# Causal masks added by VectorE in two attention stages, and a seam between two stages taken tile by tile

## The chip, the core and the metric

The kernel runs on one core of a Trainium2 chip, as one program of five engines: TensorE (PE, with its weight loads as PEld), VectorE (DVE), ScalarE (ACT), GpSimd (POOL) and SyncE (SP), which issues DMAs. The metric is the device time of one execution in microseconds (us), the median of several.

## What is computed

Two transformer layers on x of 4 batches x 512 rows x 256 columns, in float32. Four stages matter here, in this order:

- latent-key attention (16 heads, causal): scores of 512 queries against 512 keys in a latent space; where a key lies after its query the score is taken out before the softmax;
- cosine attention (16 heads, not causal) with a feed-forward part, whose result goes through an output product, a layer norm and a sum into x;
- a gated linear recurrence over the rows;
- after a workspace stage, LoRA attention (16 heads of 16 columns, causal): again a masked softmax.

```python
scores = jnp.einsum('bshd,bthd->bhst', qf, kf) * SCALE
mask = jnp.tril(jnp.ones((s, s), bool))
scores = jnp.where(mask[None, None], scores, jnp.finfo(scores.dtype).min)
p = jax.nn.softmax(scores, axis=-1)
```

A workspace stage of the same kind ends the kernel.

## The kernel before

The queues of each engine are written out by hand, with semaphores between them. A tile is 128 rows (P); 512 rows (S) are four tiles (TI). Only blocks on or under the diagonal are computed, so a head has four row tiles `qi` of (qi+1)*128 keys. A mask is needed only in the last 128 columns of each of them, the corner.

**Latent-key stage** (`mla_attention`). 32 periods, one for each of 4 batches x 8 pairs of heads; period n has heads j = 0 and 1. The scores of one head lie in three PSUM banks of 512 columns: `qi` 3 in bank 0, 2 and 0 in bank 1, 1 in bank 2. TensorE's order in a period: `scores(n, 0)`, `spread_sums(n-1)` (L824), `project(n+1, 1)` (L766), `scores(n, 1)`, `attend(n-1)` (L836), `project(n+1, 0)`, `turn_probs` of both heads (L810), and pieces of other work. `scores` begins with three bf16 products of the identity and the mask (L789), which write the corners, and adds the score products to them (L798); each row tile but the first is split in two products, one for the plain part and one for the corner. A float32 product is two passes, so two MATMUL records. VectorE's order: `maxima(n, 0)` (four reductions, L539), `rope_queries(n+1)` (L530, L531), `maxima(n, 1)`, `normalise(n-1)`, `copy_turned`, and then whatever rows of the next batch or of the next stage need. ScalarE takes the exponents of head 0 (L685), then copies the spread sums (`rb`, L678), which `attend(n-1)` waits for, then the exponents of head 1.

**Cosine seam.** At the end of a batch TensorE turns the outputs and multiplies them by `cos_wout` (L1540), two half products for each row tile, n = 0 to 7. For all four tiles at once VectorE then takes the layer norm statistics (L71, L74, L76), GpSimd a power (L1334), VectorE scales (L1212), multiplies by `gout` (L1218) and adds to x (L1221). After the last batch the block of instructions ends: all engines meet, GpSimd clears the semaphores not cleared before, all meet again, and the recurrence begins with a product that repeats values (`repeat(0)`, L2093) and two that make gates (L2030). VectorE's first scan step (L1750, L1757) waits for the repeat.

**LoRA stage.** 16 groups of four heads. In a group `it` TensorE runs six units u: the scores of two heads of the next group (L3237, banks 0, 1 or 4, 5 for even or odd u) beside the turned scores of the two other heads of this group (L3244, banks 2, 3 or 6, 7). The bf16 mask products (L3210) are issued for an even unit behind its scores and for the odd one ahead of them. VectorE's `maxima` (L2997) reduces each unit: 2 x 512 columns for units 0 and 1, 2 x 384 for 2 and 3, 2 x 256 and 2 x 128 for 4 and 5. The scores of unit u+2 wait for the maxima of unit u, because they take its banks. Behind the six units come the group's pieces: `out` (L3190, bank 0, which waits for the maxima of unit 4), `turn` q and k (L3163), in some groups one more (L3142, L3202 or L2950), then `shift` (L3170), which reads the maxima of all six units, then `attend` (L3183) and others. The units of the next group wait for what these made.

```python
for piece in LORA_OPENING:
    fill(piece)
for it in range(-1, LAST + 1):
    for u in range(LORA_UNITS):
        products(it, u)
    for piece in lora_pieces(it):
        fill(piece)
```

Of the kernel before, what the change touches and what calls it, by code (L numbers as in the profile page):

```python
# [14 lines left out]
P = 128  # L15
# [358 lines left out]
def mla_attention(nc, g, w):  # L374


    with ExitStack() as ctx:
# [64 lines left out]
        with nc.Block() as block:  # L442
# [15 lines left out]
            def _(dve):  # L458
# [266 lines left out]
            def _(pe):  # L725
# [57 lines left out]
                def scores(n, j):  # L783
# [4 lines left out]
                    for at, width in CAUSAL_MASKS:  # L788
                        pe.matmul(sc[:, j, at:at + width], ident_b[:, :], g["mask_b2"][:, 0:width], start=True, stop=False)  # L789
# [165 lines left out]

def cos_plan():
# [32 lines left out]
    for b in range(B):  # L989
# [16 lines left out]
        take(("outputs", b), (4, 5), ("y_done", "y_done"))  # L1006
        for n in range(2 * TI):
            take(("on", b, n), (2 * (n % 2), 2 * (n % 2) + 1), ("ta_done", "td_done"))
            if b + 1 < B:
                if 0 < n < 2 * TI - 1:  # L1010
                    project(b + 1, n + 1, COS_NEXT_BANKS[(n + 1) % 2])
                piece(("turn", "q", b + 1, n), COS_NEXT_BANKS[n % 2])
    return waits, filled, emptied, banks


def cosine_attention(nc, g, loads):
    with ExitStack() as ctx:
# [36 lines left out]
        ps = k.ps("cos_ps", [P, 8, 512])  # L1054
        po = ps[:, 4:6, 0:2 * (COS_D + 1)].rearrange("p a (q c) -> p a q c", c=COS_D + 1)
        y = [ps[:, 4 + i // 2, (i % 2) * D:(i % 2 + 1) * D] for i in range(TI)]
        waits, filled, emptied, banks = cos_plan()
# [3 lines left out]
                 "n2_ready", "norm_ready", "tanh_ready", "rec_var", "rec_rstd", "rec_xn", "za_ready", "ln_ready", "lg_ready")  # L1061
# [18 lines left out]
        with nc.Block() as block:  # L1080
            @block.sync
            def _(sp):
# [4 lines left out]
                k.clear_done(sp, [s[n] for n in names if n not in ("ta_done", "td_done", "y_ready", "y_var", "y_rstd", "y_done")])  # L1087

            @block.vector
            def _(dve):  # L1090
# [132 lines left out]

                def recurrent_rows():
# [7 lines left out]
                for b in range(B):  # L1232
# [49 lines left out]
                    add_outputs(b)  # L1282

            @block.gpsimd
            def _(pool):
# [21 lines left out]
                for b in range(B):  # L1307
# [25 lines left out]
                    pool.wait_ge(s["y_var"], b + 1)  # L1333
                    pool.tensor_tensor(rstd[:, :], ve[:, :], nh[:, 0:TI], ALU.pow).then_inc(s["y_rstd"], 1)  # L1334
# [103 lines left out]
            def _(pe):  # L1438
# [92 lines left out]
                def project_outputs(b, n):  # L1531
# [7 lines left out]
                    for a in range(8):  # L1539
                        last = pe.matmul(y[i], onT[:, n % 2, a, :], wout[:, 8 * half + a, :],  # L1540
# [2016 lines left out]
```

## Time and profile before

| | before |
|---|---|
| three runs | 2067.32, 2066.86, 2066.14 us, median 2066.86 |
| profiled execution: time, span | 2068.46, 2066.7 us |
| granted TensorE clock, mean | 0.982 |
| busy: PE, PEld | 1925.8 (93%), 1306.4 (63%) us |
| busy: DVE, ACT, POOL | 1018.1 (49%), 807.6 (39%), 520.6 (25%) us |
| mask products on PE, busy | L789 24.6 us (bf16, 128 wide) and 17.4 us (256 wide), L3210 26.9 us |

The profile is one execution. Busy times of PE include the tail of each product, which overlaps the next, so a busy PE is not a full one; the distance between the starts of two products is what a product costs. A row of a timeline begins with its start and its length in us; "x14" are fourteen instructions merged, and in brackets stands the idle time of the engine before it and who ended it.

### The profile page before, as it was taken

Reading aid. Unit: us, or ns where it says so; the run is one execution under the profiler, and the core shown is the slowest. Engines: PE = TensorE matmul, PEld = TensorE weight load, DVE = VectorE, ACT = ScalarE, POOL = GpSimd, SP = SyncE. Lnnn points to the kernel's source line nnn. Section 1 sums busy time; section 2 is a strip of 40 time slices with the busy share of each in tenths; the row PEclk is TensorE's granted clock in tenths of the full one; section 3 lists DMA queues with packets and bytes.
Section 4 is the critical chain, followed back from the end, with each engine's and each line's share of the span. In section 5 each row is a group of like instructions: output and inputs, shape, how many; then the busy total and the mean of one; then the engine's idle time right before and its main releaser. Section 6 shows DMA issues by size and latency. Waiting matters only on the chain. (4 is left out here: it accounts for less than half of the span.)

```text
span 2066.7 us, 31136 instructions
## 1 busy us (share of the span) xinstructions
PE 1925.8 (93%) x12078; PEld 1306.4 (63%) x12078; DVE 1018.1 (49%) x2232; ACT 807.6 (39%) x1780; POOL 520.6 (25%) x621
## 2 busy tenths in 40 slices
PE   7999999999999999999999999978977799999876
PEld 5667767676766776677667766733344555556644
DVE  3555565546423334333333422279885565556444
ACT  2553544435433324332342244224424234445332
POOL 2332232223201110101010100035552144552222
PEclk9999999999999999999999999989999989999998
DMA  6000000000020000000000000020000000000001
GB/s 237 1 1 1 1 1 1 1 1 1 1 79 1 1 1 1 1 1 1 1 1 1 1 1 1 1 73 0 1 1 1 1 1 1 2 1 2 1 1 41
DMA packets 9777, 24.08 MB, mean 12 GB/s; under 512 B 2449, under 2 KB 6305, under 8 KB 8865
## 3 DMA queue, kind: packets, MB, share of 16 engines
q1 hardware_dynamic: 8336, 18.92, 2.5%
q10 hardware_dynamic: 1296, 3.18, 0.4%
q8 instruction: 97, 1.59, 0.3%
q14 instruction: 48, 0.39, 0.1%
HBM read 20.00 MB, written 2.10 MB: 11 GB/s over the span
## 5 line engine op out<-in xcount | busy, mean ns | idle before, releaser
L1518 PEld LDWEIGHTS cos_ps<-cos_vx,cos_probs 128*128 128x128 f32 x2048 | 239.0, 191 | 31.4 <-issue 30.1
L1518 PE MATMUL cos_ps<-cos_vx,cos_probs 128*128 128x129 f32 x2048 | 239.5, 274 | 1.0 <-DVE cos_on L1198 1.0
L1509 PE MATMUL cos_ps<-lead_room,cos_kT 128*128 128x512 f32 x512 | 230.7, 594 | 4.0 <-ACT lead_room L1361 2.4
L1390 ACT ACTIVATE cos_probs<-cos_ps 128x512 f32<-128x512 f32 x256 | 150.7, 598 | 165.0 <-PE cos_ps L1509 163.8
L685 ACT ACTIVATE probs<-sc,nmax 128x512 f32<-128x512 f32 (+3 forms) x256 | 132.5, 525 | 164.5 <-DVE nmax L539 162.2
L1301 POOL TENSOR_TENSOR cos_qrs<-cos_qse,neg_half 128x4 f32<-128x4 f32 x59 | 59.5, 1008 | 443.8 <-DVE cos_qse L1180 443.8
L1509 PEld LDWEIGHTS cos_ps<-lead_room,cos_kT 128*128 128x128 f32 x512 | 94.5, 190 | 104.7 <-issue 98.5
L798 PE MATMUL sc<-kT,qT 128*128 128x128 f32 (+2 forms) x896 | 154.4, 324 | 3.3 <-POOL qT L623 1.9
L1178 DVE TENSOR_REDUCE cos_qss<-cos_qsq 128x4 f32<-128x512 f32 x59 | 40.4, 685 | 225.7 <-ACT cos_qsq L1369 225.7
L798 PEld LDWEIGHTS sc<-kT,qT 128*128 128x128 f32 x896 | 125.2, 191 | 25.1 <-issue 2.1
L2997 DVE TENSOR_REDUCE cos_wq<-tail_ps 128x2 f32<-128x1024 f32 (+3 forms) x128 | 101.8, 823 | 67.5 <-PE tail_ps L3210 59.0
L766 PE MATMUL pq<-xnT,wap 128*128 128x512 f32 x256 | 123.7, 606 | 1.5 <-DVE swp L531 1.5
L539 DVE TENSOR_REDUCE nmax<-sc 128x1 f32<-128x512 f32 (+3 forms) x256 | 111.9, 483 | 26.4 <-PE sc L798 23.4
L1540 PE MATMUL cos_ps<-cos_wout,cos_onT 128*128 128x256 f32 x512 | 115.7, 379 | 0.0
L1497 PE MATMUL cos_ps<-cos_wq,lead_room 128*128 128x512 f32 x236 | 111.0, 593 | 0.0
L619 POOL TENSOR_TENSOR rot<-swp,ropeT 128x512 f32<-128x512 f32 x32 | 40.7, 1271 | 271.5 <-DVE swp L531 271.5
L3101 ACT ACTIVATE room<-tail_ps 128x768 f32<-128x768 f32 (+1 forms) x96 | 84.2, 883 | 60.5 <-PE tail_ps L3244 60.4
L3237 PE MATMUL tail_ps<-gla_vT 32*128 32x128 f32 (+3 forms) x704 | 95.3, 391 | 13.3 <-DVE cos_wq L2997 4.6
L1540 PEld LDWEIGHTS cos_ps<-cos_wout,cos_onT 128*128 128x128 f32 x512 | 94.9, 190 | 11.8 <-issue 0.2
L1882 POOL TENSOR_TENSOR gla_qs<-gla_st,gla_qT 128x512 f32<-128x512 f32 x64 | 81.4, 1293 | 69.8 <-DVE gla_st L1757 69.8
L551 DVE COPY probsT<-sc 128x512 f32<-128x512 f32 (+1 forms) x128 | 65.3, 552 | 64.8 <-PE sc L810 64.8
L3244 PE MATMUL tail_ps<-gla_vT 32*128 32x256 f32 (+3 forms) x512 | 94.1, 472 | 0.0
(495 smaller groups left out, 3373.6 us busy)
## 6 DMA issues: line engine op xcount, KB each, us to landing
onT<-in_mla_wqT SPq DMA_DIRECT2D x1, 2048.0 KB, 9.5
lead_room<-in_mla_wo SPq DMA_DIRECT2D x1, 2048.0 KB, 19.8
cos_wq<-in_cos_wq SPq DMA_DIRECT2D x1, 2048.0 KB, 25.6
cos_wout<-in_cos_wout SPq DMA_DIRECT2D x1, 2048.0 KB, 7.5
out<-x SPq DMA_DIRECT2D x4, 512.0 KB, 2.9
x<-in_x SPq DMA_DIRECT2D x1, 1536.0 KB, 15.0
wq_pe<-in_mla_wq_pe ACTq DMA_DIRECT2D x1, 1024.0 KB, 14.6
x<-in_x SPq DMA_DIRECT2D x1, 512.0 KB, 4.3
```

The source lines that it names most:

```text
L539: red = dve.tensor_reduce(nmax[:, j, qi:qi + 1], sc[:, j, at:at + (qi + 1) * P], AX.X, ALU.max, negate=True)
L685: ex = act.activation(probs[:, j, at:at + (qi + 1) * P], sc[:, j, at:at + (qi + 1) * P], ACT.Exp, bias=nmax[:, j, qi:qi + 1], accum_out=ls ...
L766: last = pe.matmul(pq[:, :], wap[:, c, p, kind, :], xnT[:, b % 2, c, :], start=(c == 0), stop=(c == DC - 1))
L798: last = pe.matmul(sc[:, j, at + lo:at + hi], qT[:, n % 2, j, qi * P:(qi + 1) * P], kT[:, b % 2, j, lo:hi], start=False, stop=(hi == (qi + ...
L1390: act.activation(probs[:, n % 2, kj, :], ps[:, kj, :], ACT.Exp).then_inc(s["e_done"], 1)
L1497: last = pe.matmul(ps[:, banks["project", b, u], :], xnT[:, b % 2, c, i * P:(i + 1) * P], wq[:, c, 512 * hq:512 * (hq + 1)], start=(c == 0 ...
L1509: pe.matmul(ps[:, kj, :], kT[:, b % 2, kj * P:(kj + 1) * P], qT[:, hq % 2, h % 4, :], start=True, stop=True).then_inc(s["s_ready"], 1)
L1518: last = pe.matmul(po[:, qi // 2, qi % 2, :], probs[:, n % 2, kj, qi * P:(qi + 1) * P], vx[:, b % 2, kj, :], start=(kj == 0), stop=(kj == ...
L1540: last = pe.matmul(y[i], onT[:, n % 2, a, :], wout[:, 8 * half + a, :], start=(half == 0 and a == 0), stop=(half == 1 and a == 7))
L2997: last = dve.tensor_reduce(qs[:, batch % 2, qi, h:h + 2, LORA_HD], ps[:, at:at + 2, col:col + n], AX.X, ALU.max, negate=True)
L3237: last = pe.matmul(ps[:, at + j, col + lo:col + hi], qT[r:r + LORA_SLOT, qi * P:(qi + 1) * P], kT[r:r + LORA_SLOT, n % 2, lo:hi], start=no ...
L3244: turned = pe.matmul(ps[:, at + 2 + j, col:col + w], kT[r:r + LORA_SLOT, t % 2, kj * P:(kj + 1) * P], qT2[r:r + LORA_SLOT, kj * P:], start ...
```

## The change

- Latent-key stage: the three mask products of a head are gone, and each row tile is one product with its own start and stop (8 MATMUL records for a head where there were 14). In `maxima` VectorE adds the float32 mask to the corner in PSUM, in place, ahead of the reductions of each bank: 128 columns in bank 0, 256 in bank 1, 128 in bank 2, each followed by a drain. That is 3 additions a head, 192 in all.
- LoRA stage: the mask products are gone (`masks`), each row tile of a unit is one product for each head, and VectorE adds the bf16 mask to the two corners of a unit (2 x 128 columns for units 0 to 3, 2 x 256 for units 4 and 5), with a drain: 6 additions a group, 96 in all.
- Cosine seam: in the last batch VectorE takes the outputs in three parts, tiles 0 and 1 after `copy_outputs` 5, tile 2 after `copy_outputs` 7, tile 3 at the end; tile 3 has a bank of its own (7). Behind its last output product TensorE issues the recurrence's first repeat and the first half of its gates in the cosine block. The PSUM tensor is shared by the last three blocks. Four more semaphores are cleared between the blocks.

```diff
                     for qi in CAUSAL_ORDER:
                         if qi != 0:
                             dve.wait_ge(s["s_ready"], 6 * n + 3 * j + CAUSAL_BANK[qi] + 1)
+                            at, width = CAUSAL_MASKS[CAUSAL_BANK[qi]]
+                            corner = sc[:, j, at:at + width].rearrange("p (n k) -> p n k", k=P)
+                            dve.tensor_tensor(corner, corner, g["mask"][:, :].unsqueeze(1).to_broadcast([P, width // P, P]),
+                                              ALU.add)
+                            dve.drain()
...
-                    for at, width in CAUSAL_MASKS:
-                        pe.matmul(sc[:, j, at:at + width], ident_b[:, :], g["mask_b2"][:, 0:width], start=True, stop=False)
...
-                        for lo, hi in ((0, qi * P), (qi * P, (qi + 1) * P)):
-                            if hi > lo:
-                                last = pe.matmul(sc[:, j, at + lo:at + hi], qT[:, n % 2, j, qi * P:(qi + 1) * P],
-                                                 kT[:, b % 2, j, lo:hi], start=False, stop=(hi == (qi + 1) * P and qi != 2))
+                        last = pe.matmul(sc[:, j, at:at + (qi + 1) * P], qT[:, n % 2, j, qi * P:(qi + 1) * P],
+                                         kT[:, b % 2, j, 0:(qi + 1) * P], start=True, stop=True)
...
+COS_LAST_BANK = 7
+COS_LAST_TILES = ((0, 1), (2,), (3,))
...
+                def add_last(n):
+                    b, tiles = B - 1, COS_LAST_TILES[n]
+                    lo, hi = tiles[0], tiles[-1] + 1
+                    dve.wait_ge(s["y_ready"], b + n + 1)
+                    for i in tiles:
+                        dve.bn_stats(stats[:, i, :], y_last[i])
+                    dve.drain()
+                    for i in tiles:
+                        dve.bn_aggr(mv[:, i, :], stats[:, i, :])
+                    dve.drain()
+                    dve.tensor_scalar(ve[:, lo:hi], mv[:, lo:hi, 1], LN_EPS, None, ALU.add).then_inc(s["y_var"], 1)
+                    dve.wait_ge(s["y_rstd"], b + n + 1)
+                    for i in tiles:
+                        last = dve.tensor_scalar(yn[:, i, :], y_last[i], mv[:, i, 0:1], rstd[:, i:i + 1],
+                                                 ALU.subtract, ALU.mult)
+                    last.then_inc(s["y_done"], 1)
+                    dve.drain()
+                    dve.tensor_tensor(yn[:, lo:hi, :], yn[:, lo:hi, :], gout[:, :].unsqueeze(1).to_broadcast([P, hi - lo, D]),
+                                      ALU.mult)
+                    dve.drain()
+                    xi = x[:, b * TI + lo:b * TI + hi, :]
+                    dve.tensor_tensor(xi, yn[:, lo:hi, :], xi, ALU.add)
...
+                        if b + 1 == B and n in (5, 7):
+                            add_last((n - 5) // 2)
+                    if b + 1 < B:
+                        add_outputs(b)
+                    else:
+                        add_last(2)
...
+                def open_recurrence():
+
+                    free(("recurrent", 0))
+                    pe.wait_ge(s["by_a"], emptied["gla_v", "r", 0, 1])
+                    repeat_values(pe, g, ps, 0).then_inc(s["rec_opened"], 1)
+                    for c in range(DC):
+                        last = pe.matmul(ps[:, 6, :], g["gla_wg"][:, c, 0:P], xnT[:, 0, c, :], start=(c == 0),
+                                         stop=(c == DC - 1))
+                    last.then_inc(s["rec_opened"], 1)
+                    pe.wait_ge(s["rec_opened"], 2)
...
-                repeat(0)
-                for key in GLA_OPENING:
+                pe.nop().then_inc(s["vrep_ready"], 1)
+                pe.nop().then_inc(s["filled"], 1)
+                for key in GLA_OPENING[1:]:
                     fill(key)
...
             dve.wait_ge(s["s_ready"], LORA_UNITS * group + u + 1)
+            lo, width = LORA_MASKS[u // 2]
+            corner = ps[:, at:at + 2, lo:lo + width]
+            dve.tensor_tensor(corner, corner, g["mask_b2"][:, 0:width].unsqueeze(1).to_broadcast([P, 2, width]), ALU.add)
+            dve.drain()
...
             if n <= LAST:
-                if u % 2 == 0:
-                    free(("scores", n, u))
+                free(("scores", n, u))
...
-            if n <= LAST and ahead:
-                last.then_inc(s["s_ready"], 1)
-            elif n <= LAST:
-                masks(u, False).then_inc(s["s_ready"], 1)
-                free(("scores", n, u + 1))
-                masks(u + 1, True)
+                if n <= LAST and (qi, kj, col, w) == chunk[-1]:
+                    last.then_inc(s["s_ready"], 1)
```

## Rows read from the trace of the kernel before

**Rows 1.** Windows, latent-key stage and recurrence: window, its length, then busy PE, PEld, DVE, ACT, POOL, clock.

```profile
37.87:572.70 534.83, 520.96 (x3093) 373.60 (x3091) 290.96 (x705) 253.84 (x717) 155.71 (x143) 1.00 0.00 1
...
1363.92:1530.00 166.08, 148.68 (x588) 57.26 (x588) 152.74 (x242) 66.98 (x105) 99.31 (x81) 0.96 0.07 22
```

**Rows 2.** Timeline of a plain period of the latent-key stage, from its start.

```profile
361.89 0.38 PE L789 MATMUL sc<-mask_b,ident_b 128*128 128x128 bf16 x3
...
362.11 2.41 PE L798 MATMUL sc<-kT,qT 128*128 128x384 f32 x14
...
364.35 0.60 PE L824 MATMUL po<-ident,rlw 128*128 128x128 f32 x4
...
364.79 1.88 PE L766 MATMUL pq<-xnT,wap 128*128 128x512 f32 x4
...
366.26 0.60 ACT L678 ACTIVATE rb<-po 128x512 f32<-128x512 f32 x1
366.51 0.38 PE L789 MATMUL sc<-mask_b,ident_b 128*128 128x128 bf16 x3
...
369.07 2.37 PE L836 MATMUL po<-probsT,kc 128*64 128x512 f32 x16
```

**Rows 3.** Groups by line and form: additions and products of VectorE out of PSUM.

```profile
L1750 DVE TENSOR_TENSOR gla_ps<-gla_ps,gla_kT 128x512 f32<-128x512 f32 x64 | 41.1, 687 | 7.0 <-PE gla_ps L2093 6.9
...
L2984 DVE TENSOR_TENSOR room<-tail_ps,lora_rl 128x256 f32<-128x256 f32 x16 | 6.8, 425 | 1.2
```

**Rows 4.** Source view of L836: what it waited for, us and times, PE and PEld together.

```profile
  ACT rb L678: 10.4, 10
```

**Rows 5.** Timeline of a loaded period of the latent-key stage: one head's reductions.

```profile
335.64 1.68 DVE L539 TENSOR_REDUCE nmax<-sc 128x1 f32<-128x512 f32 x4
```

**Rows 6.** Timeline of the seam.

```profile
1352.98 1.43 DVE L71 BATCH_NORM_STATS2 cos_stats<-cos_ps 128x6 f32<-128x256 f32 x4 [6.22 <-PE cos_ps L1540]
...
1356.23 1.90 DVE L1212 TENSOR_SCALAR cos_fy<-cos_ps,cos_mv,cos_rstd 128x256 f32<-128x256 f32 x4 [1.12 <-POOL cos_rstd L1334]
1358.23 1.23 DVE L1218 TENSOR_TENSOR cos_fy<-cos_fy,cos_gout 128x1024 f32<-128x1024 f32 x1
1359.53 1.23 DVE L1221 TENSOR_TENSOR x<-cos_fy,x 128x1024 f32<-128x1024 f32 x1
...
1361.81 2.08 PE L2093 MATMUL gla_ps<-gla_vT,gla_sel 64*128 64x512 f32 x4 [8.86 <-PEq L59]
...
1363.92 1.30 DVE L1750 TENSOR_TENSOR gla_ps<-gla_ps,gla_kT 128x512 f32<-128x512 f32 x2 [1.86 <-PE gla_ps L2093]
```

**Rows 7.** Timeline of a long LoRA group, from its first unit to the next group's.

```profile
1822.95 0.70 PE L3237 MATMUL tail_ps<-gla_vT 32*128 32x512 f32 x2 [0.69 <-ACT lead_room L3080]
...
1824.03 0.40 PE L3210 MATMUL tail_ps<-mask_b,ident_b 128*128 128x128 bf16 x4
1824.35 3.42 DVE L2997 TENSOR_REDUCE cos_wq<-tail_ps 128x2 f32<-128x1024 f32 x3 [6.72 <-PE tail_ps L3210]
...
1830.22 0.66 PE L3190 MATMUL tail_ps<-ident,room 128*128 128x128 f32 x4
1830.32 1.02 DVE L2997 TENSOR_REDUCE cos_wq<-tail_ps 128x2 f32<-128x512 f32 x2 [0.18 <-PE tail_ps L3237]
...
1833.31 0.60 PE L3170 MATMUL tail_ps<-ident,cos_wq 128*128 128x128 f32 x4
...
1839.77 0.70 PE L3237 MATMUL tail_ps<-gla_vT 32*128 32x512 f32 x2 [0.79 <-ACT room L3094]
```

**Rows 8.** Timeline of a short LoRA group: its first unit and its shift.

```profile
1883.90 0.70 PE L3237 MATMUL tail_ps<-gla_vT 32*128 32x512 f32 x2
...
1892.54 0.60 PE L3170 MATMUL tail_ps<-ident,cos_wq 128*128 128x128 f32 x4
```

**Rows 9.** Windows around a fall of the clock in the LoRA stage, columns as in rows 1.

```profile
1716.40:1722.40 6.00, 3.18 (x34) 1.56 (x32) 5.85 (x7) 2.05 (x2) 5.56 (x8) 1.00 0.00 0
1722.40:1725.80 3.40, 3.40 (x34) 2.58 (x32) 2.17 (x3) 1.48 (x2) 1.52 (x4) 0.50 0.00 0
```

More of the change, by code:

```diff
@@ L1012, in cos_plan @@
                 piece(("turn", "q", b + 1, n), COS_NEXT_BANKS[n % 2])
+    take(("recurrent", 0), (0, 1, 6), ("e_done", "e_done", "e_done"))
     return waits, filled, emptied, banks
@@ L1086, in _ @@
                 sp.wait_ge(s["td_done"], 2 * TI * B)
-                k.clear_done(sp, [s[n] for n in names if n not in ("ta_done", "td_done", "y_ready", "y_var", "y_rstd", "y_done")])
+                k.clear_done(sp, [s[n] for n in names if n not in ("ta_done", "td_done", "y_ready", "y_var", "y_rstd", "y_done", "by_a", "by_v", "e_done",
+                                                             "rec_opened")])
             @block.vector
@@ L1652, with repeat_values @@
 WS_AHEAD = B - 1
+def repeat_values(pe, g, ps, t):
+    b, p = divmod(t, GLA_PAIRS)
+    half, values = gla_values(p)
+    for w in range(2):
+        rows = slice(64 * w, 64 * w + 64)
+        last = pe.matmul(ps[:, GLA_REPEAT_BANKS[t % 2][w], :], g["gla_sel"][rows, values[w], :],
+                         g["gla"]["vT"][rows, b % 2, half, :], start=True, stop=True)
+    return last
 def slot_rows(g):
@@ L2090, in repeat @@
                         pe.wait_ge(s["emptied_a"], emptied["v", b, half])
-                    for w in range(2):
-                        rows = slice(64 * w, 64 * w + 64)
-                        last = pe.matmul(ps[:, GLA_REPEAT_BANKS[t % 2][w], :], g["gla_sel"][rows, values[w], :],
-                                         vT[rows, b % 2, half, :], start=True, stop=True)
-                    last.then_inc(s["vrep_ready"], 1)
+                    repeat_values(pe, g, ps, t).then_inc(s["vrep_ready"], 1)
                 def sums(t):
@@ L3204, in fill @@
             last.then_inc(s["filled"], 1)
-        def masks(u, first):
-            col, width = LORA_MASKS[u // 2]
-            for j in range(2):
-                last = pe.matmul(ps[:, 4 * (u % 2) + j, col:col + width], ident_b[:, :], g["mask_b2"][:, 0:width],
-                                 start=first, stop=not first)
-            return last
         def products(it, u):
@@ L3229, in products @@
             chunk = LORA_CHUNKS[u // 2]
-            ahead = u % 2 == 1
             for qi, kj, col, w in chunk:
                 if n <= LAST:
-                    for lo, hi in ((0, w - P), (w - P, w)) if ahead else ((0, w),):
-                        for j in range(2):
-                            r = LORA_SLOT * (mine_ + j)
-                            if hi > lo:
-                                last = pe.matmul(ps[:, at + j, col + lo:col + hi], qT[r:r + LORA_SLOT, qi * P:(qi + 1) * P],
-                                                 kT[r:r + LORA_SLOT, n % 2, lo:hi],
-                                                 start=not ahead and (qi, kj, col, w) == chunk[0],
-                                                 stop=ahead and hi == w and (qi, kj, col, w) == chunk[-1])
+                    for j in range(2):
+                        r = LORA_SLOT * (mine_ + j)
+                        last = pe.matmul(ps[:, at + j, col:col + w], qT[r:r + LORA_SLOT, qi * P:(qi + 1) * P],
+                                         kT[r:r + LORA_SLOT, n % 2, 0:w], start=True, stop=True)
                 if t >= 0:
```

31 lines of the change are left out of this document (21 added, 10 removed).

## The prediction

> **What bounds the kernel now.** I read the windows by stage first. In the latent-key stage TensorE is busy 520.96 of 534.83 us and VectorE 290.96 of them; in the recurrence VectorE is busy 152.74 of 166.08 us [rows 1]. So the first stage goes at TensorE's pace, the recurrence at VectorE's. Then the timelines, since a busy share does not say which wait ends last. In a plain latent-key period products follow each other without a gap, and the copy that `attend` needs is done at 366.86 (366.26 + 0.60), 2.21 us before L836 starts at 369.07 [rows 2]: VectorE and ScalarE have slack there. In a few periods VectorE has just done rows of another batch or stage; there its four reductions run back to back [rows 5] and L836 waits for that copy. The source view counts ten such waits on PE and PEld together, so five periods [rows 4]. In the LoRA stage a group is different. VectorE's reductions begin 1.40 us after the group's first product and end at 8.39 us (1830.32 + 1.02 - 1822.95), three in one piece of 3.42 us, the later ones with gaps of about 0.18 us [rows 7]. Scores of unit u+2 wait for the maxima of unit u, so through the six units VectorE is the pace-maker already. Then `out` (L3190) starts at 7.27 us, right behind the maxima of unit 4, and `shift` (L3170) at 10.36 us in a long group [rows 7] and 8.64 us in a short one [rows 8], the latter only 0.25 us after the last maximum.
>
> **The change, part by part.**
>
> *Latent-key stage, TensorE.* The three masks of a head take 0.22 us (361.89 to 362.11), the 14 score products 2.24 us (362.11 to 364.35). A 512-column pass costs 0.43 us (364.79 to 366.51 for four) [rows 2]. The unsplit products stream the same 2 x 1280 columns, five times 512, so 2.15 us. Saved: 0.22 + 0.09 = 0.31 us a head, 0.62 us a period.
>
> The Trainium skill ("TensorE: Matmul & The Clock Gate", Back-to-back issue gap) gives some 81 ns for a product of 128 columns in a stream where each has its weight load; by that the three masks would cost about 0.27 us, an estimate, and the stage would gain 3 us more. The rows have 0.22 us for the three, and the trace decides.
>
> *Latent-key stage, VectorE.* The trace has no addition of a mask, but in-place work in PSUM of the same kind: 0.687 us for 512 columns, 0.425 us for 256 [rows 3]; by the line through these 128 columns cost 0.29 us. A head gets 0.29 + 0.425 + 0.29 = 1.0 us. A drain between two dependent instructions costs 0.07 us (1358.23 + 1.23 to 1359.53) [rows 6]; three make 0.21. Total 1.25 us a head. That the mask is read from SBUF and broadcast should change nothing; bounds are 0.8 us (three times the 0.29 of the smallest) and 2.1 us (three of 0.687).
>
> In a plain period, attend would be ready 0.62 us earlier and the copy at most 1.25 us later: 2.21 - 0.62 - 1.25 = 0.34 us are left [rows 2]. So plain periods gain the whole 0.62 us. What lies behind the additions on VectorE (rope, then the second head's maxima) has GpSimd's rotation and ScalarE's exponents behind it; both have several us before `scores` and `turn_probs` of that head. In a loaded period VectorE's chain sets when `attend` starts; the saving ahead of it is lost and the 1.25 us are paid. I count six: the five of [rows 4] and one for two periods that come close. Four heads (the first, and those that open a batch and wait for their keys) have their masks in a wait that stays, 4 x 0.22 = 0.9 us. Sum: 26 x -0.62 + 6 x 1.25 + 0.9 = -7.7 us. Ends: -20 us (64 x 0.31, no loaded period) and, with 2.1 us a head, where the 0.34 turns into a wait of 0.51 in each plain period: 26 x (-0.11) + 6 x 2.1 + 0.9 = +11 us.
>
> *Seam.* VectorE's chain is 1352.98 to 1360.76 (1359.53 + 1.23) [rows 6]. For one tile of four at the end, statistics fall from 1.43 to about 0.4, scaling from 1.90 to 0.5, the two 1024-column passes from 1.23 to 0.425 each [rows 3, 6]: 1.0 + 1.4 + 1.6 = 4.0 us less. GpSimd's power stays. TensorE's extra products (four repeats, four gates: 8 x 0.43 = 3.4 us at most) end about when VectorE's shortened chain of 3.7 us does. The next block began at 1361.81 and the first scan step only at 1363.92, behind the repeat [rows 6]; with the repeat done ahead it starts at once, 1.9 us less. For clearing four more semaphores I take 0.2 us; bounds are 0 and 0.7 (two thirds of the 1.05 us between 1360.76 and 1361.81, which hold six). The parts that go earlier stand between `copy_outputs` 5 and 6 and behind 7; TensorE is a turn ahead of those copies, and I cost them at nothing (if not, 1 to 2 us). The recurrence is VectorE's, so it moves up as a whole: -5.7 us, between -7 and -3.
>
> *LoRA stage.* A group gets 4 x 0.425 + 2 x 0.687 = 3.07 us of additions and 6 x 0.07 of drains, 3.5 us. Off that: the first reduction needn't wait for masks (1824.03 to 1824.35) [rows 7], some 0.25 us; the three gaps, 0.5 us; and neighbours without a wait overlap a little (four reductions of 1280 columns together, 1.96 us by the line of [rows 3], run in 1.68 [rows 5]), 0.3 us over the six. The six units end 2.4 us later. `shift` reads them all, so a short group grows by 2.4 us. In a long one, `out` waits for unit 4, behind five of the six additions: 4 x 0.425 + 0.687 + 5 x 0.07 = 2.7 less 0.7 us of the same kind, 2.0 us, and the pieces up to `shift` follow (12.4 us, still behind the last maximum). Removed masks give nothing there: they stood in waits for VectorE. Eight groups of each: 16 x 2.2 = +35 us. Ends: 56 us if nothing is absorbed, 0 if `shift` came late enough anyway.
>
> **Sum.** -7.7 - 5.7 + 35 = +21.6 us. On the profiled execution, 2068.46, that is 2090.1; it lies 1.6 us over the median of the runs, so 2088.5 on the median's scale; I say 2088.
>
> **Rivals.**
>
> *A, forecast:* 70%.
>
> *B, faster: the additions do not reach LoRA's path.* If `shift` or what follows it waited for something else, the 35 us fall away and 2066.9 - 13.4 = 2053 us remain. For it: TensorE is busy most of a group. Against: 0.25 us between last maximum and shift in a short group [rows 8], and `out` at the heel of unit 4 [rows 7]. It decides when a group grows by less than 13.4 / 16 = 0.84 us. 12%.
>
> *C, slower still: TensorE's clock falls in the groups.* One group shows it: in the 6.0 us before, VectorE held the units up, TensorE was busy 3.18 us, and then the clock was 0.50 of 2.4 GHz, 1.2 GHz, for 3.4 us [rows 9]. Such a fall costs up to 1.7 us; one in each of 16 groups gives 27 us more, 2115 us. Against it: in the new group no single wait should exceed 1 us. 10%. The Trainium skill names this effect ("TensorE: Matmul & The Clock Gate", Why this matters for your kernels): no idle gaps between bursts of products, or the array is back at half its clock. The trace agrees [rows 9].
>
> *D: additions dearer than [rows 3] say,* half as much again: 16 x 1.75 = 28 us in the LoRA stage, 6 x 0.63 + 26 x 0.29 = 11 us in the latent-key stage, where the 0.34 us of slack is then gone; 39 us more, 2127 us. In-place work in PSUM at 0.687 us [rows 3] speaks against it. 4%.
>
> *E, no change:* half of B, the groups growing by 0.84 us and 2067 us. 4%.
>
> **How the numbers follow.** A's own range is 2076 to 2102: LoRA between 1.6 us a group (26 us) and 2.8 (45), latent-key between -11 and -3. With the rivals left out on each side but part of B's and C's, the range for 8 in 10 is 2073 to 2106. A change under 0.2%, 4 us, can't be told from none here. Faster: B, 12%. Same: E, 4%. Slower: A, C and D, 84%.
>
> **What would show it.** Right: plain latent-key periods 0.6 us shorter and the stage 6 to 10 us; additions of 0.28, 0.42 and 0.69 us; the recurrence's first scan 1 us or two behind the cosine block's last sum, 5 to 6 us earlier against the stage ahead; LoRA groups 2 to 2.5 us longer, with `shift` right behind the last maximum in short groups. Wrong: a group that keeps its length (B), windows at clock 0.5 in each group (C), waits of L836 in plain periods (the 0.34 us of slack was not there).

## The result, and the profile after

The changed kernel takes 2096.97 us, the median of four runs (2095.71 to 2100.46); the kernel before took 2067.09 us beside it (2066.14 to 2070.49). The ratio is 1.0149, 95% interval 1.0135 to 1.0163: 30 us slower, where 21 were forecast, inside the range and inside that of case A.

The two profiled executions (spans 2066.7 and 2094.0 us) can be cut at the same events:

| from ... to | before, us | after, us | difference | forecast |
|---|---|---|---|---|
| start ... last attend of the latent-key stage | 556.31 | 548.69 | -7.6 | -7.7 |
| ... last output product of the cosine stage | 796.26 | 796.28 | 0.0 | 0 |
| ... first scan step (seam) | 11.35 | 5.08 | -6.3 | -5.7 |
| ... last scan step | 153.34 | 153.34 | 0.0 | 0 |
| ... first LoRA score product (workspace stage) | 154.86 | 158.30 | +3.4 | 0 |
| ... last maximum of the LoRA stage | 248.62 | 283.04 | +34.4 | +35 |
| ... end | 146.00 | 149.26 | +3.3 | 0 |

The changed stages came out close to their sums. The 6.7 us that were not forecast stand in two stretches whose code did not change. The two spans differ by 27.3 us and the medians by 29.9: the profiled execution of the kernel before lies 1.4 us above its median, that of the kernel after 1.3 us below.

*Latent-key stage.* The windows of the kernel after, columns as in [rows 1]. VectorE does 61 us more in a stage that is 5.5 us shorter from its first mask or score product on, and TensorE has fewer products; the clock's mean is no longer 1.00:

```profile
35.76:565.06 529.30, 507.41 (x2516) 323.64 (x2516) 351.80 (x897) 254.28 (x715) 153.35 (x141) 0.99 0.00 1
1350.05:1516.00 165.95, 146.62 (x581) 56.66 (x582) 152.39 (x242) 67.09 (x105) 99.09 (x80) 0.96 0.07 23
```

The plain period of [rows 2], in the kernel after:

```profile
360.32 2.32 PE L799 MATMUL sc<-kT,qT 128*128 128x512 f32 x8
...
361.38 0.30 DVE L540 TENSOR_TENSOR sc<-sc,mask 128x128 f32<-128x128 f32 x1
361.75 0.69 DVE L544 TENSOR_REDUCE nmax<-sc 128x1 f32<-128x512 f32 x1
...
362.36 0.42 DVE L540 TENSOR_TENSOR sc<-sc,mask 128x256 f32<-128x256 f32 x1
...
362.48 0.60 PE L825 MATMUL po<-ident,rlw 128*128 128x128 f32 x4
...
365.01 0.60 ACT L683 ACTIVATE rb<-po 128x512 f32<-128x512 f32 x1
...
366.89 2.38 PE L837 MATMUL po<-probsT,kc 128*64 128x512 f32 x16
```

From scores to attend TensorE needs 6.57 us (366.89 - 360.32) where it needed 7.18 (369.07 - 361.89 in [rows 2]), so the 0.62 us that a plain period gains are there. The copy ends at 365.61, 1.28 us ahead of attend. The prediction left 0.34. The first addition starts 1.06 us after the first product, while the other two banks are still being written; what VectorE loses to additions it saves in part in waits for those banks.

The additions of both stages by line and form, answering to [rows 3]: 0.29, 0.42 and 0.69 us for 128, 256 and 512 columns. The bf16 mask of L3063 and the float32 mask of L540 cost the same at 256 columns:

```profile
L540 DVE TENSOR_TENSOR sc<-sc,mask 128x128 f32<-128x128 f32 x128 | 37.5, 293 | 16.3 <-PE sc L799 15.9
L3063 DVE TENSOR_TENSOR ps<-ps,mask_b 128x256 f32<-128x256 f32 x64 | 27.2, 425 | 54.2 <-PE ps L3294 54.0
L540 DVE TENSOR_TENSOR sc<-sc,mask 128x256 f32<-128x256 f32 x64 | 27.0, 423 | 0.6 <-PE sc L799 0.6
L3063 DVE TENSOR_TENSOR ps<-ps,mask_b 128x512 f32<-128x512 f32 x32 | 22.1, 691 | 1.0 <-PE ps L3294 0.9
```

The source view of attend (L837), PE and PEld together. [Rows 4] had 10.4 us in ten; it is 28.1 in sixteen:

```profile
  ACT rb L683: 28.1, 16
```

Two of these waits stand out. In period 14 the first head's additions and maxima stand behind rows of the next batch and of the next stage on VectorE: the first addition (257.04) comes 5.34 us after the first score product (251.70), where in the plain period it comes after 1.06. The timeline, and the windows ahead of and from its attend on, columns as in [rows 1]:

```profile
257.04 0.29 DVE L540 TENSOR_TENSOR sc<-sc,mask 128x128 f32<-128x128 f32 x1
...
260.67 0.60 ACT L683 ACTIVATE rb<-po 128x512 f32<-128x512 f32 x1
...
261.32 3.99 PE L837 MATMUL po<-probsT,kc 128*64 128x512 f32 x16 [2.98 <-ACT rb L683]
```

```profile
253.90:261.30 7.40, 4.44 (x17) 2.34 (x15) 7.03 (x20) 2.75 (x9) 0.00 (x1) 0.99 0.00 0
261.30:264.70 3.40, 3.38 (x10) 1.23 (x12) 2.52 (x7) 1.75 (x7) 3.12 (x3) 0.51 0.03 7
```

Before, the same attend waited 1.49 us and the clock stayed at 1.00. Now it waits 2.98 us, TensorE's clock goes to 1.2 of 2.4 GHz for 3.4 us, and sixteen products take 3.99 us instead of 2.38. Period 16 shows the same again (2.76 us, then 3.97 us for the products). The traces of runs 2 and 4, which have this part too, show the same two falls. That is what rival C describes, in a stage where the prediction had not looked for it. The length of the wait alone does not decide it: in period 18 attend waits 2.0 us and the clock stays at 1.00.

*Seam*, answering to [rows 6], which this row of the kernel before completes:

```profile
1361.77 0.33 SPq L1714 DMA_DIRECT2D ws_start<-in_ws_start  x1
```

In the kernel after:

```profile
1345.38 0.43 DVE L1240 BATCH_NORM_STATS2 cos_stats<-ps 128x6 f32<-128x256 f32 x1 [3.17 <-PE ps L1585]
...
1346.38 0.55 POOL L1379 TENSOR_TENSOR cos_rstd<-cos_ve,neg_half 128x1 f32<-128x1 f32 x1 [5.76 <-DVE cos_ve L1245]
...
1346.97 0.54 DVE L1248 TENSOR_SCALAR cos_fy<-ps,cos_mv,cos_rstd 128x256 f32<-128x256 f32 x1 [0.67 <-POOL cos_rstd L1379]
1347.60 0.42 DVE L1252 TENSOR_TENSOR cos_fy<-cos_fy,cos_gout 128x256 f32<-128x256 f32 x1
1348.10 0.43 DVE L1256 TENSOR_TENSOR x<-cos_fy,x 128x256 f32<-128x256 f32 x1
...
1349.82 0.33 SPq L1782 DMA_DIRECT2D ws_start<-in_ws_start  x1
...
1350.05 1.30 DVE L1818 TENSOR_TENSOR ps<-ps,gla_kT 128x512 f32<-128x512 f32 x2
```

Statistics 0.43 for 1.43 us, scaling 0.54 for 1.90, the two passes 0.42 and 0.43 for 1.23 each. The first scan stands 1.52 us behind the last sum (3.16 before). Between the last sum and the next block's first DMA, where the semaphores are cleared, lie 1.29 us (1348.53 to 1349.82) for ten semaphores and 1.01 us (1360.76 to 1361.77) for six.

*LoRA.* The short group that comes ahead of the one in [rows 8] (1872.45 to 1883.90 before), its start, its end and its shift:

```profile
1885.96 0.70 PE L3294 MATMUL ps<-gla_vT 32*128 32x512 f32 x2
...
1887.13 0.43 DVE L3063 TENSOR_TENSOR ps<-ps,mask_b 128x256 f32<-128x256 f32 x1 [4.59 <-PE ps L3294]
1887.64 1.23 DVE L3066 TENSOR_REDUCE cos_wq<-ps 128x2 f32<-128x1024 f32 x1
1888.78 0.42 DVE L3063 TENSOR_TENSOR ps<-ps,mask_b 128x256 f32<-128x256 f32 x1
1888.92 0.59 PE L3294 MATMUL ps<-gla_vT 32*128 32x384 f32 x2 [0.87 <-DVE cos_wq L3066]
...
1889.28 1.23 DVE L3066 TENSOR_REDUCE cos_wq<-ps 128x2 f32<-128x1024 f32 x1
```

```profile
1895.62 1.02 DVE L3066 TENSOR_REDUCE cos_wq<-ps 128x2 f32<-128x512 f32 x2
...
1896.80 0.63 PE L3239 MATMUL ps<-ident,cos_wq 128*128 128x128 f32 x4 [0.27 <-DVE cos_wq L3066]
...
1899.64 0.70 PE L3294 MATMUL ps<-gla_vT 32*128 32x512 f32 x2
```

VectorE now works without a gap: addition, drain, reduction, and an addition starts 0.09 us before the recorded end of the reduction ahead of it (1887.64 + 1.23 against 1888.78). TensorE stands before each pair of scores (0.87 us here). The last maximum ends 10.68 us after the group's start (8.40 before; [rows 7] show 8.39 for another group), shift follows 0.16 us later, and the group takes 13.68 us for 11.46. The long group of [rows 7]:

```profile
1831.13 0.70 PE L3294 MATMUL ps<-gla_vT 32*128 32x512 f32 x2 [0.69 <-ACT lead_room L3149]
...
1840.17 0.66 PE L3259 MATMUL ps<-ident,room 128*128 128x128 f32 x4 [0.77 <-DVE cos_wq L3066]
...
1840.79 1.02 DVE L3066 TENSOR_REDUCE cos_wq<-ps 128x2 f32<-128x512 f32 x2
...
1843.26 0.60 PE L3239 MATMUL ps<-ident,cos_wq 128*128 128x128 f32 x4
...
1849.73 0.70 PE L3294 MATMUL ps<-gla_vT 32*128 32x512 f32 x2 [0.79 <-ACT room L3163]
```

`out` (L3259) waits 0.77 us for the maxima of unit 4 and starts at 9.04 us instead of 7.27; shift comes at 12.13, 1.45 us behind the last maximum (1841.81): here it does not wait for it. The group takes 18.60 us for 16.82.

### The profile page after: what moved, and what is told of

It is laid out like the page before. It is cut to its first block and busy times, and to the rows that moved or that the text cites. A ratio compares the mean times of both kernels' runs of the same rounds, so it can differ in the third digit from the quotient of the medians.

```text
span 2094.0 us, 29846 instructions
## 1 busy us (share of the span) xinstructions
PE 1900.6 (91%) x11118; PEld 1237.4 (59%) x11118; DVE 1123.8 (54%) x2526; ACT 808.8 (39%) x1780; POOL 519.9 (25%) x623
## 3 DMA queue, kind: packets, MB, share of 16 engines
q8 instruction: 90, 1.47, 0.3%
## 5 line engine op out<-in xcount | busy, mean ns | idle before, releaser
L1563 PEld LDWEIGHTS ps<-cos_vx,cos_probs 128*128 128x128 f32 x2048 | 239.0, 191 | 31.4 <-issue 30.1
L1563 PE MATMUL ps<-cos_vx,cos_probs 128*128 128x129 f32 x2048 | 239.5, 274 | 1.0 <-DVE cos_on L1209 1.0
L1554 PE MATMUL ps<-lead_room,cos_kT 128*128 128x512 f32 x512 | 230.7, 594 | 4.0 <-ACT lead_room L1406 2.4
L1435 ACT ACTIVATE cos_probs<-ps 128x512 f32<-128x512 f32 x256 | 150.7, 598 | 165.0 <-PE ps L1554 163.8
L799 PE MATMUL sc<-kT,qT 128*128 128x512 f32 (+3 forms) x512 | 151.1, 439 | 4.4 <-DVE probsT L556 2.5
L3294 PE MATMUL ps<-gla_vT 32*128 32x256 f32 (+3 forms) x512 | 100.0, 508 | 48.7 <-DVE cos_wq L3066 39.9
L544 DVE TENSOR_REDUCE nmax<-sc 128x1 f32<-128x512 f32 (+3 forms) x256 | 119.7, 488 | 15.2 <-issue 1.4
L1585 PE MATMUL ps<-cos_wout,cos_onT 128*128 128x256 f32 x512 | 115.7, 379 | 0.0
L1542 PE MATMUL ps<-cos_wq,lead_room 128*128 128x512 f32 x236 | 111.0, 593 | 0.0
L3066 DVE TENSOR_REDUCE cos_wq<-ps 128x2 f32<-128x1024 f32 (+3 forms) x128 | 102.7, 823 | 7.4 <-issue 0.4
L1585 PEld LDWEIGHTS ps<-cos_wout,cos_onT 128*128 128x128 f32 x512 | 94.9, 190 | 11.9 <-issue 0.3
L3299 PE MATMUL ps<-gla_vT 32*128 32x256 f32 (+3 forms) x512 | 99.3, 502 | 0.0
```

The lines of the kernel that those rows point to most:

```text
L544: red = dve.tensor_reduce(nmax[:, j, qi:qi + 1], sc[:, j, at:at + (qi + 1) * P], AX.X, ALU.max, negate=True)
L799: last = pe.matmul(sc[:, j, at:at + (qi + 1) * P], qT[:, n % 2, j, qi * P:(qi + 1) * P], kT[:, b % 2, j, 0:(qi + 1) * P], start=True, stop ...
L1435: act.activation(probs[:, n % 2, kj, :], ps[:, kj, :], ACT.Exp).then_inc(s["e_done"], 1)
L1542: last = pe.matmul(ps[:, banks["project", b, u], :], xnT[:, b % 2, c, i * P:(i + 1) * P], wq[:, c, 512 * hq:512 * (hq + 1)], start=(c == 0 ...
L1554: pe.matmul(ps[:, kj, :], kT[:, b % 2, kj * P:(kj + 1) * P], qT[:, hq % 2, h % 4, :], start=True, stop=True).then_inc(s["s_ready"], 1)
L1563: last = pe.matmul(po[:, qi // 2, qi % 2, :], probs[:, n % 2, kj, qi * P:(qi + 1) * P], vx[:, b % 2, kj, :], start=(kj == 0), stop=(kj == ...
```

## The experiments

Theory T is the prediction's: the three parts act each in its own stage, latent-key and seam save, and in the LoRA stage the additions lie on VectorE's chain, which sets TensorE's pace. The first rival is that the parts interact, or that what a profile shows does not appear in the median; the second is that the clock, and not the additions' own time, is what costs.

### 1 to 4: the parts alone

The edits are the hunks of the change itself: the seam alone, the latent-key part alone, the LoRA part alone, and seam and latent-key together.

> The kernel before with the seam part of the change alone. Theory T (the three parts act in their own stages and add up): in the trace of the whole change the first scan stands 6.3 us closer to the last output product than before, so this kernel takes 2061 us (2059 to 2063), and the latent-key stage and the LoRA groups keep their times. Rival (the parts of the recurrence that go earlier hold TensorE up in the cosine block, or the 3.4 us more that the workspace stage took in the whole change come from the seam part): then the workspace stage is 3 to 4 us longer here too and 2064 to 2065 us remain.

> The kernel before with the latent-key part alone. T: the stage ends 6 to 8 us earlier, plain periods 0.62 us shorter, the loaded periods longer; 2060 us (2058 to 2062). Rival (the gain seen in the profile of the whole change lies in the stage's opening, where the clock rose earlier in that execution, and not in the additions): then by the median only 4 us or less are gained, 2063 us or more.

> The kernel before with the LoRA part alone. T: the groups take 34 us more, 2101 us (2099 to 2104), with short groups 2.2 us and long ones 1.8 to 2.0 us longer. Rival (some of the 34 us is lost only in the company of the other parts): under 2097 us. If the 3.3 us more behind the last group in the whole change belong to the LoRA part, it is 2104 us.

> The whole change without its LoRA part. T: the sum of the two gains, -6 and -7: 2054 us (2051 to 2057). Rival (the two do not add, since what comes ahead shifts later stages against the clock's falls): 2058 us or more, with more windows at a clock of 0.5 behind the recurrence than before.

The kernel before took 2066.45 us beside them (23 runs, 2062.32 to 2069.33).

| run | median us | ratio, 95% | stage's own difference in the trace |
|---|---|---|---|
| seam | 2064.29 | 0.9985 (0.9973 to 0.9996) | seam -6.3 |
| latent-key | 2060.34 | 0.9978 (0.9966 to 0.9991) | periods 1 to 31: -5.8 |
| LoRA | 2101.45 | 1.0171 (1.0158 to 1.0184) | groups +35.4 |
| seam and latent-key | 2055.71 | 0.9949 (0.9937 to 0.9961) | -6.3 and -5.8 |

The differences of the medians are -2.2, -6.1 and +35.0, together +26.7 beside the +29.9 of the whole. Each has an interval of some 2.5 us to either side, so no interaction is shown, and one of a few us is not excluded. The LoRA part alone makes the kernel slow, as T says. Its undisturbed groups are those of the whole change, 18.59 us for a long one and 13.68 for the short one.

The latent-key part keeps to the low end of T. From the start of period 1 (its first mask or score product) to the last attend it saves 5.8 us in this run and in run 4, and 5.9 us in the whole change. The rest of the 7.6 us in the whole change's profile belongs to the opening: TensorE's clock rose earlier in that execution, and the products that fold the queries took 5.5 us where they took 11.3 in the profile of before.

The seam's 6.3 us are in every trace, but by the median it gains 2.2 us, and 4.6 where the latent-key part is there too. T missed here: it gave 2061 us, and the 2064.29 measured is the number of its rival, which expected 3 to 4 us more behind the seam. The stretch behind it, from the first scan to the first LoRA product, lasts between 306.1 and 313.9 us in the fourteen traces of this study (one for each kernel), with the same instructions in it but for the opening (308.2 before, 311.6 after); the longer it is, the more of it TensorE's clock is at 1.2 GHz, by and large: 28.7 us in the shortest, 47.8 us in the longest, which is that of the seam alone. With the full seam part the mean of its length is 310.7 us (five traces), without it 310.1 (eight). So the traces show no cost that the seam part puts into the next stage, only a scatter as large as the gain. With one trace for each kernel a cost of a few us is not excluded.

### 5: the additions only where VectorE has slack

```diff
+MLA_LATE = (6, 9, 10, 14, 16, 18, 31)
...
-                            at, width = CAUSAL_MASKS[CAUSAL_BANK[qi]]
+                            if n not in MLA_LATE:
+                                at, width = CAUSAL_MASKS[CAUSAL_BANK[qi]]
...
-                    for at, width in CAUSAL_MASKS:
+                    for at, width in (CAUSAL_MASKS if n in MLA_LATE else ()):
```

The seven periods are the five in which attend waits for the copy in the trace of before ([rows 4]) and two that come close; in them the score products are split as before.

> The kernel before with the latent-key part in 25 of 32 periods; in periods 6, 9, 10, 14, 16, 18 and 31, where VectorE is late and attend waits for the copy, the masks stay on TensorE. T (the additions cost in the loaded periods what they earn in the plain ones, and in two of them, 14 and 16, they also let the clock fall to 1.2 GHz for 3.4 us each): the loaded periods are back at their lengths of before, no window at 0.5 lies inside the stage, 24 plain periods gain 0.62 us each, 14 us in all: 2053 us (2050 to 2056). Rival (loaded periods are not where the gain went): as the latent-key part alone, 2060 us.

It took 2051.62 us (2050.13 to 2057.46) beside 2066.64 of before (15 runs), ratio 0.9933 (0.9919 to 0.9946): 15 us faster, 9 more than the part in all periods. The source view of its attend and its windows:

```profile
  ACT rb L687: 11.1, 10
```

```profile
36.30:552.00 515.70, 502.92 (x2627) 330.52 (x2628) 337.20 (x854) 252.98 (x715) 153.42 (x141) 1.00 0.00 1
```

Ten waits as in [rows 4], no fall of the clock behind the opening, and from period 1 to the last attend 492.8 us where before took 505.7: 13.0 us, where T said 14. (The profiled execution is the slowest of the five, at 2057.46 us.) In the part as made, periods 6, 9, 10, 14, 16 and 18 had grown by 0.69, 0.05, 0.91, 2.49, 1.50 and 0.92 us; here periods 6, 9, 10, 14 and 18 have their old lengths to 0.02 us, and period 16 keeps 0.34 us. The rival falls.

### 6 to 8: what the LoRA additions cost, and where

Three kernels with the products of the LoRA part. In 6 the four lines of the addition are gone; in 7 they stand under a condition; in 8 they are made twice:

```diff
+            if u == LORA_UNITS - 1:
+                lo, width = LORA_MASKS[u // 2]
+                corner = ps[:, at:at + 2, lo:lo + width]
...
```

```diff
+            for _ in range(2):
                 dve.tensor_tensor(corner, corner, g["mask_b2"][:, 0:width].unsqueeze(1).to_broadcast([P, 2, width]), ALU.add)
                 dve.drain()
```

> The LoRA part without its additions: no mask is put on the LoRA scores by any engine (the maxima are then taken over unmasked scores; GpSimd still sets the masked exponents to zero, so the softmax stays causal). It measures the terms that the prediction took off the additions. By the prediction the six units end 0.25 (no wait for the masks) and 0.5 us (gaps) earlier than in the kernel before: 0.5 to 0.9 us a group, 8 to 14 us in all, 2052 to 2058 us. Rival (TensorE sets the pace again as soon as VectorE is a little faster, or the removed products lay wholly in waits): 2064 to 2067 us.

> As the run without masks, but with the addition of unit 5 alone (2 x 256 columns, 0.69 us and a drain). T (the prediction's step: in a long group out waits for unit 4, so five of six additions count, in a short group shift waits for all six): eight short groups grow by 0.75 us and the long ones by nothing, 6 us over the run without masks. Rival (VectorE takes the pieces behind its maxima in order, so each group grows by the whole addition): 12 us over it.

> The LoRA part with each addition of the mask made twice. T (from here on nothing more is absorbed, each microsecond of addition lies on the path): a short group grows by 3.5 us more, a long one by 2.8, 50 us over the LoRA part alone: 2151 us (2145 to 2157). Rival C (waits of TensorE grow past the point where its clock falls, in every group): 25 us more than that, 2170 us or above, with windows at 0.5 in each group.

Beside 2066.64 us of before they took 2057.21 (ratio 0.9956, 0.9942 to 0.9969), 2061.46 (0.9974, 0.9964 to 0.9984) and 2173.45 us (1.0520, 1.0505 to 1.0535). The lengths of groups, from first score product to first score product, at full clock except in the last column (a group with a fold has one more product, L2950 in the kernel before, ahead of `shift`):

| group (its start before) | before | no mask | unit 5 alone | all (the change) | twice |
|---|---|---|---|---|---|
| short (1872.45) | 11.46 | 10.68 | 11.33 | 13.68 | 17.45 |
| with a fold (1805.89) | 17.06 | 16.29 | 16.71 | 19.08 | 23.88 |
| long (1822.95) | 16.82 | 16.06 | 16.05 | 18.60 | 23.88 |
| long (1839.77) | 17.57 | 16.80 | 16.80 | 19.35 | 24.46 |
| last maximum, from the start (1872.45) | 8.40 | 7.56 | 8.33 | 10.68 | 14.26 |

Run 6 prices what the prediction took off the additions: 0.84 us at the last maximum and 0.76 us a group, where the prediction had 0.75 for the wait and the gaps. Over the stage it is 9.6 us. Against it the six additions cost 3.12 us at the last maximum, drains included.

Run 7 is the sharpest. The last addition alone moves the last maximum by 0.77 us in all of these groups, and yet the long groups keep their length to 0.01 us, the fold groups grow by 0.42 and the short ones by 0.65 us; 3.9 us over the stage, by the median 4.3, where T said 6 and the rival 12. That is T's step: in a long group what counts ends with unit 4. T's count was wrong, though: of the sixteen groups only three grow by 0.63 to 0.65 us, where T had eight short ones; eight keep their length to 0.01 us, and the other five lie between or at the end of the stage. Here is unit 5 of run 7 in a long and in a short group; in the first, shift (L3175) comes 1.3 us behind the last maximum, in the second it waits for it:

```profile
1841.83 0.70 DVE L2999 TENSOR_TENSOR tail_ps<-tail_ps,mask_b 128x512 f32<-128x512 f32 x1
...
1842.60 1.02 DVE L3002 TENSOR_REDUCE cos_wq<-tail_ps 128x2 f32<-128x512 f32 x2
...
1844.88 0.60 PE L3175 MATMUL tail_ps<-ident,cos_wq 128*128 128x128 f32 x4
```

```profile
1873.74 1.02 DVE L3002 TENSOR_REDUCE cos_wq<-tail_ps 128x2 f32<-128x512 f32 x2
...
1874.91 0.63 PE L3175 MATMUL tail_ps<-ident,cos_wq 128*128 128x128 f32 x4 [0.45 <-DVE cos_wq L3002]
```

Run 8 goes beyond T: 72 us over the LoRA part where T said 50 and rival C 70 or more. The additions themselves keep to T: in the short group the last maximum comes 3.58 us later. The rest goes with the clock: it is at 1.2 GHz for 147.3 us of the stage, where run 3 has 34.1, and in the long group of 1822.95 the stretch behind the last maximum, whose code is the same, takes 9.3 us where it takes 7.9 in the kernel after. The windows of the first 6.4 us of the long group of 1822.95 or the one behind it, in the kernel before, after and in run 8, with the stretch that follows in run 8:

```profile
1822.95:1829.35 6.40, 6.23 (x70) 3.45 (x70) 4.56 (x5) 4.15 (x5) 1.63 (x4) 1.00 0.01 3
```

```profile
1831.13:1837.53 6.40, 4.28 (x40) 1.77 (x44) 4.93 (x8) 3.53 (x4) 1.22 (x3) 1.00 0.00 0
```

```profile
1907.42:1913.80 6.38, 3.69 (x32) 1.35 (x32) 4.83 (x8) 2.75 (x3) 1.22 (x3) 1.00 0.00 0
1913.80:1924.00 10.20, 8.28 (x53) 6.74 (x50) 7.96 (x15) 3.63 (x5) 5.60 (x11) 0.50 0.00 0
1763.37:1971.04 207.67, 156.97 (x1161) 94.56 (x1161) 131.72 (x228) 72.28 (x98) 62.80 (x122) 0.80 0.00 1
```

TensorE is busy 6.23, then 4.28, then 3.69 us of such a stretch, and in the last case its clock halves for the 10.2 us that follow. Over nine groups of run 8 the mean is 0.80 (the last row); over the same nine in the change it is 1.00. The busy share alone does not tell the cases apart. The LoRA part alone (run 3) has a fall behind 3.72 us busy of 5.39, a larger share than the 4.28 of 6.40 that had none:

```profile
1824.71:1830.10 5.39, 3.72 (x32) 1.35 (x32) 3.99 (x6) 2.75 (x3) 1.22 (x3) 1.00 0.00 0
1830.10:1836.90 6.80, 5.88 (x48) 4.87 (x44) 5.76 (x11) 3.03 (x4) 1.94 (x5) 0.50 0.00 1
```

The whole change has such falls in the groups ahead of its nine undisturbed ones, for instance in the one that starts at 1679.84, where no wait between the products of the units is longer than 0.96 us:

```profile
1679.84:1684.57 4.73, 3.06 (x29) 1.11 (x32) 3.41 (x5) 3.29 (x4) 0.82 (x2) 1.00 0.00 0
1684.57:1687.98 3.41, 3.33 (x28) 1.95 (x32) 2.98 (x5) 1.29 (x3) 0.81 (x2) 0.50 0.02 5
```

No single wait in the first stretch of run 8 is longer than 1.47 us. The Trainium skill describes such an effect in another kernel ("TensorE: Matmul & The Clock Gate", A second HAM failure mode: psum-queue depth-cycling): as its products go through PSUM banks, TensorE idles so briefly and so often between groups of them that the clock swings between its two levels. The trace agrees: short waits ahead of each pair of products, and a clock that goes to 1.2 GHz and back in every group of run 8.

### 9: the seam in two

The last batch in three parts, with the recurrence's opening left in its own block: the diff takes `open_recurrence` and its call away and puts this back.

```diff
-                pe.nop().then_inc(s["vrep_ready"], 1)
-                pe.nop().then_inc(s["filled"], 1)
-                for key in GLA_OPENING[1:]:
+                repeat(0)
+                for key in GLA_OPENING:
```

> The seam part without its opening: the last batch's outputs in three parts, but the recurrence's first repeat and its gates stay behind the meeting of the engines. T (4.0 us from the shorter chain, 1.9 from the repeat done ahead): from the last output product to the first scan 11.35 us before, 5.06 us with the whole seam part; here 7.0 us (6.8 to 7.3), with a wait for the repeat of 1.9 us or so. By the median 2063 us (2060 to 2065). Rival (the engines meet no earlier with the tiles alone, since the repeat runs beside VectorE's chain in the full version): 9 us or more.

2064.63 us beside 2067.54 of before (17 runs), ratio 0.9985 (0.9974 to 0.9996); from the last output product to the first scan 6.81 us. So in the trace the tiles are worth 4.5 us and the opening 1.75. By the medians the tiles alone gain 2.9 us and the whole seam part 2.2, so the opening's share stands in the traces only. The wait that the opening takes away, in this run:

```profile
1357.52 1.94 PE L1704 MATMUL ps<-gla_vT,gla_sel 64*128 64x512 f32 x4 [4.45 <-PEq L59]
...
1359.50 1.30 DVE L1804 TENSOR_TENSOR ps<-ps,gla_kT 128x512 f32<-128x512 f32 x2 [1.72 <-PE ps L1704]
```

### 10 to 12: what is worth keeping

Run 10 is run 5 with the seam part; run 11 is run 5 with the LoRA stage of run 6; run 12 is all three. Their edits are those above.

> The seam part and the latent-key part in 25 periods; LoRA as before. It keeps the arithmetic of the reference in every stage. T: 2051.6 us of the selective latent-key part less what the seam gives by the median, between 2 and 6 us: 2047 us (2045 to 2050). Rival (the 6.3 us of the seam come back behind it as falls of the clock): 2050 us or more.

> The latent-key part in 25 periods and the LoRA stage without masks on its scores (GpSimd sets the masked exponents to zero as before), seam as before. T (gains of separate stages add): -15.0 and -9.4 on 2066.6, 2042 us (2039 to 2045).

> The same with the seam part. T: 2 to 6 us under the run without it, 2038 us (2035 to 2041), and faster than both kernels by over 1%. Rival (the seam's gain is lost behind it): no less than the run without it.

| run | median us | ratio to before (2067.54), 95% |
|---|---|---|
| 10 | 2046.69 | 0.9907 (0.9894 to 0.9920) |
| 11 | 2045.59 | 0.9893 (0.9876 to 0.9910) |
| 12 | 2037.99 | 0.9869 (0.9850 to 0.9888) |

T, that the gains of separate stages add, gave 2047, 2042 (2039 to 2045) and 2038. Runs 10 and 12 agree with it. Run 11 is 3.6 us over, a little outside T's range and inside its own scatter (2038.97 to 2049.32). The seam is worth 7.6 us between runs 11 and 12, beside 2.2 and 4.6 in runs 1 to 4; the mean of the three is 4.8. Run 12 beats both kernels, before by 29.6 us and after by 59. It rests on maxima over unmasked LoRA scores. A softmax takes any shift, but a row whose hidden scores lay far above its visible ones could underflow; that was not tried with other inputs. Run 10 has no such condition.

## Why the prediction was right

*The LoRA stage* carried it. That `shift` reads all six units and `out` five of them, so that additions on a pace-making VectorE come through, is shown by runs 6 and 7, and run 8 has the last maximum move as they say; rivals B and E fell with run 3. The size 2.2 us a group was made of the right terms: 3.12 us for additions and drains net of overlap (3.2 in the prediction), 0.84 us absorbed (0.75). The units end 2.28 us later for 2.4. But the total of 34.4 against 35 agrees in part by chance. The nine undisturbed groups grew by 1.85 us each (146.73 to 163.34 us), less than 2.2: the one short group among them grew by 2.22 us, the others by 1.47 to 2.02. The term that was mis-sized is the count of eight short groups at 2.4 us; run 7 shows three. The four groups ahead of the nine and the three behind them grew by 9.6 and 8.2 us, more than the 13 us that seven groups at 1.85 would make, with 23.9 us of clock at 0.5 where before had 10.2, and 11.0 where it had none. So rival C came true in a small part. The argument against it, that no single wait should exceed 1 us, did not hold it off: the clock fell also in a group whose units have no wait above 0.96 us.

*Latent-key.* Right: 0.62 us a plain period, and a loaded period pays. But -7.6 for -7.7 us is in part luck: 1.8 us of it belong to the opening, where the clock rose earlier, and the periods from 1 on saved 5.9. Outside the six loaded periods they saved 12.4 us where 15.2 were forecast, since not every period that was counted as plain gained the 0.62 us. The step that failed is the 1.25 us booked on the copy in a plain period. Measured from the plain period's first product the copy ends at 5.29 us where it ended at 4.97, so 0.32 us later; 1.28 us of slack were left and not 0.34, and the pessimistic end of +11 us was never near. The six loaded periods cost 6.6 us where 7.5 were forecast, and as a sum that is right, but a good part of it is the two falls of the clock and not the additions' own time. Run 5 takes it away but for 0.34 us. The 0.425 us of [rows 3] belongs to a product that reads PSUM and writes to SBUF, and so did not show the price of work in place; the additions in place took 0.42 us all the same. And 1.0 + 0.21 is 1.21 us a head and not 1.25.

*Seam.* -6.3 us for -5.7. VectorE's chain is 4.6 us shorter (7.78 to 3.15 us) where the prediction had 4.0: it left GpSimd's power at its old price, but for one column it takes 0.55 us where the four columns took 1.01. From the next block's first DMA to the first scan 0.23 us are left of 2.15, so 1.9 us as forecast; the clears cost 0.28 for 0.2.

*What was missed* is the distance from 2088 to 2097 us. Of it, 2.6 us lie in which execution was profiled (spans 27.3 us apart, medians 29.9). In the profile, 6.7 us stand in the workspace stage and behind LoRA's last maximum, in code that did not change, with 27.3 us of clock at 0.5 for 20.5, and 33.2 for 23.5. The prediction took these stretches as fixed. They are not: the same instructions of the workspace stage took 154.8 to 158.3 us in fourteen traces, and those of the last stretch 143.1 to 149.3. The trace of the kernel after has the longest of the fourteen in both. Whether the change makes such long stretches likelier stays open; all four executions of it have a mean clock of 0.970 to 0.972, and the parts' medians sum to 26.7 us, 3 less than the whole.

## What to carry to other kernels

Moving work from TensorE to VectorE pays where a timeline shows that VectorE's result is early, and it is worth choosing by period, not by stage: the same additions gained 6 us in all periods and 15 us in 25 of 32 (by the traces 5.8 and 13.0). Where VectorE's reductions free the banks that TensorE writes next, every addition ahead of them is paid, up to the unit that the next step reads; look for the last unit it reads, since an addition that came later cost the long groups nothing. A mask that only feeds a maximum, when the exponents are masked again, could be left out here; it holds only as long as no hidden score lies so far above the visible ones of its row that they underflow.

## What the runs showed of the hardware

- The clock of TensorE falls without a long wait. It fell behind stretches with waits of 0.2 to 1.5 us ahead of each pair of products and TensorE busy 3.69 of 6.38 us, 3.72 of 5.39, and, with no wait above 0.96 us, 3.06 of 4.73; behind 4.28 of 6.40 us it stayed. No limit comes out of these rows. With falls in every group, doubling a cost of 3.1 us a group took 72 us and not the forecast 50.
- An addition of VectorE in PSUM in place takes 0.29, 0.42 and 0.69 us for 128, 256 and 512 columns, with an SBUF operand that is broadcast, float32 (128 and 256 columns) or bf16 (256 and 512); with its drain and the overlap it takes 0.41 us of VectorE's chain for 256 columns.
- A power of GpSimd takes 0.55 us on 128 x 1 and 1.01 us on 128 x 4.
- Executions of one kernel differ by 3.5 to 13.5 us (five of run 10, twelve of run 2). Between the profiled executions the stretch from the first scan to the first LoRA product varies by 7.8 us, by and large in step with how long TensorE's clock is at 1.2 GHz in it (28.7 to 47.8 us). A gain of 6 us that every trace shows came out as 2.2, 4.6 and 7.6 us in three pairs of medians.
